# Compact statistics for the norms behind attention, and the last adapter in two halves

**Trace summary.** How to read it: one execution, slowest core, us unless ns; L and a number is a source line. 1 busy time by engine, 2 the same in 40 slices (tenths; PEclk the granted TensorE clock), 3 DMA queues, 4 the chain that set the end, 5 groups by cost and what they waited for, 6 DMA issues and landing times.

```text
span 792.1 us, 11062 instructions
## 1 busy us (share of the span) xinstructions
PE 729.1 (92%) x3918; PEld 422.2 (53%) x3918; DVE 562.0 (71%) x653; ACT 502.3 (63%) x850; POOL 146.7 (19%) x135
## 2 busy tenths in 40 slices
PE   7797999999999999999999798999997898898984
PEld 5655334434344444444434276777775675676762
DVE  4486688888988888889981337466578667879673
ACT  4553678778777877777776735355555655456551
POOL 4266102020111100000057148202020011001010
PEclk9999899999999999999999899999998999899996
DMA  5799592634628362420133013100000000000001
GB/s 166 173 288 257 191 294 85 119 98 142 138 82 214 99 143 56 135 49 12 29 108 75 28 47 106 46 10 0 1 1 0 1 0 5 23 1 0 27 1 53
DMA packets 43013, 65.40 MB, mean 83 GB/s; under 512 B 22632, under 2 KB 24936, under 8 KB 39336
## 3 DMA queue, kind: packets, MB, share of 16 engines
q1 hardware_dynamic: 42960, 64.71, 29.9%
HBM read 44.83 MB, written 19.53 MB: 81 GB/s over the span
## 4 chain that ended last, share of the span: by engine, by line
PE 72%; DVE 11%; ACT 6%; issue 4%; DMA 3%; POOL 2%; SPq 2%; ACTq 0%; DVEq 0%; POOLq 0%
PE ps L1724 18%; PE ps L1740 15%; PE ps L350 9%; PE ps L352 8%; PE ps L351 8%; PE ps L1679 7%; DVE neg_max L1355 2%; PE ps L1702 2%; DVE std L1432 2%; PE ps L1823 1%; DMA q_st<-max_parts 1%; PE ps L1882 1%; DVE amax L1502 1%; DVE ht L1516 1%; SPq L580 1%
## 5 line engine op out<-in xcount | busy, mean ns | idle before, releaser
L1355 DVE TENSOR_REDUCE neg_max<-ps 128x1 f32<-128x1024 f32 x256 | 301.0, 1219 | 63.8 <-PE ps L1679 63.5
L1087 ACT ACTIVATE probs<-ps 128x512 f32<-128x512 f32 x512 | 264.8, 605 | 72.0 <-PE ps L1724 72.0
L1724 PE MATMUL ps<-q_st,k_st 50*128 50x512 f32 x384 | 146.5, 457 | 7.4 <-ACT probs L1087 5.8
L1740 PE MATMUL ps<-probs,v_aug 128*17 128x512 f32 x1024 | 138.5, 613 | 0.7 <-ACT probs L1087 0.7
L1724 PEld LDWEIGHTS ps<-q_st,k_st 50*128 50x128 f32 x384 | 65.3, 187 | 119.7 <-ACT probs L1087 106.6
L1679 PE MATMUL ps<-k_st,q_st 48*128 48x512 f32 x384 | 117.7, 445 | 3.2 <-DMA k_st<-d_im 2.8
L1679 PEld LDWEIGHTS ps<-k_st,q_st 48*128 48x128 f32 x384 | 53.4, 188 | 16.9 <-DVE neg_max L1355 5.9
L350 PE MATMUL ps<-up_hi,n_hi 128*128 128x512 f32 x128 | 56.3, 440 | 4.2 <-DVE ht L1492 4.1
L350 PE MATMUL ps<-n_hi,ffn_hi 128*128 128x512 f32 x128 | 55.7, 435 | 0.8 <-issue 0.8
L1470 DVE TENSOR_TENSOR gf<-act_sb,ps 128x512 f32<-128x512 f32 x32 | 21.9, 684 | 47.0 <-ACT act_sb L1174 46.8
L1432 DVE RECIPROCAL std<-std 128x512 f32<-128x512 f32 x12 | 40.2, 3351 | 17.3 <-ACT std L1148 17.3
(11 more groups left out here) (193 smaller groups left out, 1166.8 us busy)
## 6 DMA issues: line engine op xcount, KB each, us to landing
hyp_w<-in_hyp SPq DMA_DIRECT2D x16, 1024.0 KB, 6.9
d_im<-qk_sb SPq DMA_DIRECT2D x24, 256.0 KB, 6.1
k_st<-d_im SPq DMA_DIRECT2D x12, 384.0 KB, 8.4
q_st<-d_im SPq DMA_DIRECT2D x10, 384.0 KB, 5.8
d_im<-qk_sb SPq DMA_DIRECT2D x24, 128.0 KB, 2.8
d_im<-qk_more SPq DMA_DIRECT2D x12, 256.0 KB, 3.7
unit_raw<-in_ffn SPq DMA_DIRECT2D x8, 384.0 KB, 4.3
x_t<-in_x SPq DMA_DIRECT2D x4, 512.0 KB, 5.6
```

The lines of the kernel that those rows point to most:

```text
L1087: nc.scalar.activation(probs[:, score_slot(m)], ps[:, ST_BANK + m % 3, :], ACT.Exp, scale=SCALE).then_inc(exp_done, 1)
L1355: nc.vector.tensor_reduce(neg_max[:, u % 2, col:col + 1], ps[:, bank:bank + 2, :].rearrange("p h x -> p (h x)"), axis=AX.X, op=ALU.max, ne ...
L1724: nc.tensor.matmul(ps[:, ST_BANK + m % 3, :], k_st[slot][to, key:key + P], q_st[slot][to, at:at + CH], start=True, stop=True).then_inc(st_ ...
L1740: last = nc.tensor.matmul(ps[32 * j:32 * j + HD + 1, AV_BANK, :], v_aug[:, quad // NQ * KT + kt, quad % NQ * JH + j, :], probs[:, score_sl ...
```

**Timings so far.**

| what | value |
| --- | --- |
| time, median of 3 runs | 796.02 us (792.11 to 798.87) |
| profiled execution, time / span | 793.85 us / 792.1 us |
| TensorE busy in the span | 729.1 us (92%) |
| VectorE busy | 562.0 us (71%) |
| ScalarE busy | 502.3 us (63%) |
| GpSimd busy | 146.7 us (19%) |
| TensorE busy, 720 to 760 us | 36.92 of 40 us, granted clock 0.96 |
| TensorE busy, 760 us to the end | 18.77 of 33 us, granted clock 0.80 |

**Task.**

```python
# layer 0: attention, then SwiGLU, each on a conditioned RMS norm
x = x + a_alpha * _attention(_ada_rmsnorm(x, t, attn_gamma_w, attn_beta_w), W_q, W_k, W_v, W_o)
x = x + f_alpha * _swiglu(_ada_rmsnorm(x, t, ffn_gamma_w, ffn_beta_w), gate_w, hidden_w, out_w, out_b)
# layer 1: layer norm with a conditioned bias
out = (input - mean) * rsqrt(var + EPS) * weight + bias
x = (out + tar_bias) * weight + bias
# layer 2: RMS norm, GELU gate, product with quantised rows and ternary weights
h = x * (scale * rsqrt(mean(x * x) + EPS))
val, gate = split(h @ up_w.T)
x = act_quant(val * gelu(gate)) @ weight_quant(down_w).T + x
# layer 3: adapter whose weights depend on the conditioning vector
x = x + relu(x @ Wd_b.T + bd) @ Wu_b.T + bu
```

**Change tried.** The statistics of the twelve norms S, V and R take a compact form. Eight products with 32 columns of the matrix of equal entries put the means of four blocks of 128 tokens into four groups of 32 partitions, 128 columns wide; they read the squares themselves, so the addition of the halves is gone. Root and reciprocal work on 128x128. A new step (SB, VB, RB) then spreads the roots over all partitions and 512 columns with four products with a selection matrix, and VectorE reads the result from PSUM. The steps' places in the list are set anew. Behind the last pair of products the steps stand in a hand-written list; the last chunk's adapter runs in two halves of 256 tokens, with its first product's two high parts ahead of the wait for the low part; and once the SwiGLU output banks are free, the small products rotate over four PSUM banks in place of two. The tile sqs serves as dnf too.

```diff
-NORM = ("N1", "N2", "N3", "W W1", "W2", "W3", "S S1", "S2", "S3", "S4", "S5")
-NORM_AT = {1: (0, 1, 1, 3, 3, 3, 4, 4, 5, 5, 5),
-           2: (0, 0, 1, 3, 3, 3, 4, 4, 4, 5, 5),
-           3: (0, 0, 0, 1, 2, 2, 3, 4, 4, 6, 6)}
-
-LAYER = ("E2", "M M1", "M2", "M3", "V V1", "V2", "V3", "V4", "V5", "R R1", "R2", "R3", "R4", "R5")
-LAYER_AT = {0: (-2, -1, -1, -1, 0, 1, 2, 3, 3, 4, 4, 5, 5, 5),
-            1: (-2, -1, -1, -1, 0, 0, 1, 2, 2, 3, 3, 5, 6, 6),
-            2: (-1, 0, 0, 0, 1, 1, 1, 2, 2, 4, 4, 5, 5, 5),
-            3: (-1, 0, 1, 1, 2, 2, 3, 4, 4, 5, 5, 5, 6, 6)}
+NORM = ("N1", "N2", "N3", "W W1", "W2", "S S1", "S2", "SB S3", "S4", "S5")
+NORM_AT = {1: (0, 1, 1, 3, 3, 4, 4, 5, 5, 5),
+           2: (0, 0, 1, 3, 3, 4, 4, 5, 5, 5),
+           3: (0, 0, 0, 1, 2, 3, 3, 4, 6, 6)}
+
+LAYER = ("E2", "M M1", "M2", "V V1", "V2", "VB V3", "V4", "R R1", "R2", "RB R3", "R4", "R5")
+LAYER_AT = {0: (-2, -1, -1, 0, 0, 1, 2, 3, 3, 4, 5, 5),
+            1: (-2, -1, -1, 0, 0, 1, 2, 3, 3, 4, 5, 5),
+            2: (-1, 0, 0, 1, 1, 2, 2, 4, 4, 5, 5, 5),
+            3: (-1, 0, 1, 2, 2, 3, 4, 5, 5, 6, 6, 6)}
...
+LAST_PARTS = 2
...
+    return out[:out.index(("U", NCH - 1, tiles - 1, 1)) + 1] + last_steps()
+
+
+def last_steps():
+
+    p, c = NCH - 2, NCH - 1
+    return [("Z", c, 0), ("D", c, 1), ("Q", c, 3), ("X2", p, 0), ("L", p, 0), ("L1", p, 0),
+            ("L2", p, 0), ("T", c, 2), ("Q1", c, 3), ("Z", c, 1), ("D", c, 2), ("T", c, 3),
+            ("Y", p, 0), ("Y1", p, 0), ("X1", c, 0), ("X2", c, 0), ("D", c, 3), ("Z", c, 2),
+            ("Z", c, 3), ("X1", c, 1), ("X2", c, 1), ("L", c, 0), ("L1", c, 0), ("L2", c, 0),
+            ("L", c, 1), ("L1", c, 1), ("L2", c, 1), ("Y", c, 0), ("Y1", c, 0), ("Y", c, 1),
+            ("Y1", c, 1)]
...
-        std = place("std", [P, CH], F32)
+        std = place("std", [P, P], F32)
+        sel = place("sel", [P, JH, P], F32)
...
+        out_read = steps.index(("E1", NCH - 1))
+        misc_banks, misc_freed, used = [], [], {6: -2, 7: -1}
+        for n, (st, _, free) in enumerate(misc):
+            if 4 not in used and steps.index(st) > out_read:
+                used[4], used[5] = -2, -1
+            bank = min(used, key=used.get)
+            last = used[bank]
+            misc_banks.append(bank)
+            misc_freed.append(misc[last][2] if last >= 0 else
+                              (y_out, 2 * NCH) if bank < 6 else None)
+            used[bank] = n
...
-                        nc.scalar.activation(std[:], ps[:, misc_bank(stat), :], ACT.Sqrt,
+                        nc.scalar.activation(std[:], ps[:, misc_bank(stat), 0:P], ACT.Sqrt,
                                              bias=eps[:, e:e + 1]).then_inc(std_done, 1)
...
-                        nc.scalar.activation(dn_hi[:], ps[:, misc_bank(("L", c)), :], ACT.Relu,
+                        nc.scalar.activation(dn_hi[:, to],
+                                             ps[:, misc_bank(("L", c, st[2])), to], ACT.Relu,
                                              bias=vecs[:, V_BD, 0:1]).then_inc(dn_hi_done, 1)
...
-                def sum_squares(st_next):
-                    dve.wait_ge(sq_done, root_n[st_next] + 1)
-                    dve.wait_ge(stat_ready, stat_n[st_next]) if stat_n[st_next] else None
-                    nc.vector.tensor_tensor(sqs[:], sq[:, 0], sq[:, 1],
-                                            ALU.add).then_inc(sqs_done, 1)
-
                 def scaled(stat, dst):
 
                     n = root_n[stat]
-                    dve.wait_ge(rstd_done, n + 1)
+                    spread = ps[:, misc_bank((stat[0] + "B", stat[1])), :]
+                    dve.wait_ge(spread_ready, n + 1)
                     nc.vector.tensor_tensor(dst, x_t[:, :, cs(stat[1])],
-                                            std[:].unsqueeze(1).broadcast_to([P, KD, CH]),
+                                            spread.unsqueeze(1).broadcast_to([P, KD, CH]),
                                             ALU.mult).then_inc(scaled_done, 1)
...
-                        dve.wait_ge(dnf_done, c + 1)
-                        nc.vector.tensor_tensor(dn_lo[:], dnf[:], dn_hi[:].bitcast(F32),
+                        dve.wait_ge(dnf_done, n + 1)
+                        nc.vector.tensor_tensor(dn_lo[:, to], dnf[:, to],
+                                                dn_hi[:, to].bitcast(F32),
                                                 ALU.subtract).then_inc(dn_lo_done, 1)
...
-                    elif kind in ("S", "M", "V", "R"):
+                    elif kind == "M":
                         dst = take_misc(st)
-                        pe.wait_ge(sqs_done, stat_n[st] + 1)
+                        pe.wait_ge(sqs_done, c + 1)
                         nc.tensor.matmul(dst, mean_w[:], sqs[:], start=True,
                                          stop=True).then_inc(stat_ready, 1)
+                    elif kind in ("S", "V", "R"):
+                        dst = take_misc(st)
+                        pe.wait_ge(sq_done, root_n[st] + 1)
+                        for g in range(JH):
+                            for k in range(KD):
+                                last = nc.tensor.matmul(
+                                    dst[32 * g:32 * g + 32, 0:P], mean_w[:, 0:32],
+                                    sq[:, k, g * P:(g + 1) * P], start=k == 0,
+                                    stop=k == KD - 1)
+                        last.then_inc(stat_ready, 1)
+                    elif kind in ("SB", "VB", "RB"):
+                        dst = take_misc(st)
+                        pe.wait_ge(rstd_done, root_n[kind[0], c] + 1)
+                        for g in range(JH):
+                            last = nc.tensor.matmul(dst[:, g * P:(g + 1) * P], sel[:, g], std[:],
+                                                    start=True, stop=True)
+                        last.then_inc(spread_ready, 1)
...
-                        pe.wait_ge(o4_hi_done, o4_n["X1", c] + 1)
-                        pe.wait_ge(o4_lo_done, o4_n["X1", c] + 1)
-                        three(pe, dst, [(wd_hi[:, b, k], wd_lo[:, b, k], o4_hi[:, k], o4_lo[:, k])
-                                        for k in range(KD)]).then_inc(l1_ready, 1)
+                        to = part_cols(st)
+                        pe.wait_ge(o4_hi_done, o4_n[("X1", c, st[2])] + 1)
+                        for k in range(KD):
+                            nc.tensor.matmul(dst[:, to], wd_hi[:, b, k], o4_hi[:, k, to],
+                                             start=k == 0, stop=False)
+                            nc.tensor.matmul(dst[:, to], wd_lo[:, b, k], o4_hi[:, k, to],
+                                             start=False, stop=False)
+                        pe.wait_ge(o4_lo_done, o4_n[("X1", c, st[2])] + 1)
+                        for k in range(KD):
+                            last = nc.tensor.matmul(dst[:, to], wd_hi[:, b, k], o4_lo[:, k, to],
+                                                    start=False, stop=k == KD - 1)
+                        last.then_inc(l1_ready, 1)
...
-                        pe.wait_ge(dn_lo_done, c + 1)
+                        to = part_cols(st)
+                        pe.wait_ge(dn_lo_done, part_no(st) + 1)
                         for f in range(KD):
                             fs = slice(f * P, (f + 1) * P)
-                            three(pe, take_misc(st, f), [
-                                (wu_hi[:, b, fs], wu_lo[:, b, fs], dn_hi[:], dn_lo[:])
+                            three(pe, take_misc(st, f)[:, to], [
+                                (wu_hi[:, b, fs], wu_lo[:, b, fs], dn_hi[:, to], dn_lo[:, to])
                             ]).then_inc(l2_ready, 1)
```

More of the change, by code:

```diff
@@ L114, in schedule, with chain @@
     behind = [[] for _ in range(len(slots) + NJ)]
-    def chain(c, begin, kinds, places):
+    def chain(c, begin, kinds, places, part=()):
         for group, at in zip(kinds, places):
-            behind[min(begin + at, len(behind) - 1)] += [(kind, c) for kind in group.split()]
+            behind[min(begin + at, len(behind) - 1)] += [(kind, c, *part)
+                                                         for kind in group.split()]
     for c in range(NCH):
@@ L138, in schedule @@
     for c in range(NCH):
-        chain(c, first["U", c] + 2 * tiles + 4, ADAPTER, ADAPTER_AT[c])
+        chain(c, first["U", c] + 2 * tiles + 4, ADAPTER, ADAPTER_AT[c], (0,))
     out = [(kind, 0) for kind in " ".join(NORM).split()] + [(NORM[0], 1)]
@@ L145, in schedule @@
         out += steps
-    return out
+    return out[:out.index(("U", NCH - 1, tiles - 1, 1)) + 1] + last_steps()
[7 more added lines that the diff above has]
+            ("Y1", c, 1)]
 def max_items():
@@ L231, in build @@
         w1_lo = place("w1_lo", [P, KD, 3 * D], F32R)
-        sel = place("sel", [P, JH, P], F32)
         cond = place("cond", [NCOND, B], F32)
@@ L319, in build @@
         g_hi = place("g_hi", [P, 3, CH], F32R)
-        dnf = place("dnf", [P, CH], F32)
```

(97 more changed lines are left out.)

**Forecast.** Behind attention TensorE was taken to bound most of the time, except where a chunk's norm chain or the kernel's end left it idle. Sum: 796 - 4 (norms) - 8 (end) = 784 us, range 774 to 795 us.

**After the run.** The kernel now needs 1.2% less time.

| | time, median | ratio to before | 95% interval |
| --- | --- | --- | --- |
| before, same comparison | 794.07 us (4 runs) | | |
| after | 783.77 us (780.09 to 786.66, 4 runs) | 0.9875 | 0.983 to 0.992 |

The account below looks back on a forecast made before the run.

Parts of the forecast that it names:

- 4 us for the norms: Norms behind attention: shorter VectorE reciprocals take off about 12 us, extra TensorE products add about 8.5; net about -4 us.
- 8 us for the end: Serial chain at the kernel's end, 19.5 us: splitting the last adapter and reordering steps give net about -8 us.
- The last adapter in two overlapping halves: End of the kernel: the last adapter takes 10.3 us; in halves about 5 us remain, a gain near 5.
- The new order: End of the kernel: the last tile's transposes no longer wait behind chunk 2's adapter, counted as 3 us.
- four reciprocals on the chain of waits: Norms on VectorE: each reciprocal 2.4 us shorter, square addition gone (some 0.5 us); four times, about 12 us off.
- Twelve norms: TensorE: statistic and spread together 1.86 us against 1.14 each; about 8.5 us added, most where TensorE is the limit.

**Why the prediction hit the time, and where it went wrong.**

**The main cause of the outcome is the new end.** With the new end alone, and all norms as before, the kernel took 784.14 us against 792.08, ratio 0.9912, and from the last tile's GELU to the end 27.3 us in place of 34.8. The compact norms alone made it slower: 796.09 us, ratio 1.0066.

The prediction said 784 us and 783.77 us were measured. It took 12 us off 796 us, the median of three runs of before: 4 us for the norms and 8 us for the end. The second term was right; the first was not. In the comparison that was timed the kernel before took 794.07 us, so 9.9 us came off and not 12: part of the agreement is the starting value.

**The end, 8 us: right, its two parts mis-sized.** From the GELU of the last tile's first half to the end the kernel before took 34.8 us, and four kernels with the new end 26.1 us (the kernel after), 27.3 us (the new end alone), 27.6 us (after with the first norm in full form) and 27.7 us (after with doubled spreads): 7.1 to 8.7 us less.
- The last adapter in two overlapping halves was to gain near 5 us: from the end of the last tile's addition to the end of the last output addition, it gained 7.2, from 11.4 to 4.2 us. The prediction left out TensorE's clock. In the kernel before, no product ran from 778 to 780 us, and from 780 us on the clock was granted at 0.50, 1.2 GHz, so the adapter's twelve products took some 0.43 us each. After, TensorE had work from the other half, and the clock was at full in the whole adapter. Filler products in the kernel before kept the clock at 1.00 and shortened its adapter to 8.9 us: 2.5 us are the clock's. With the new order but one whole adapter it took 8.1 us, so the halves themselves give 3.8 us. The 0.8 us between 8.9 and 8.1 go with the first product's high parts, which no longer wait for the subtraction (1.24 us on the chain of the kernel before, absent from the chain with the adapter whole); this was not timed alone. The Trainium skill, TensorE: Matmul & The Clock Gate, What's actually happening, says that the array gets half its clock pulses after it has stood idle; the filler run agrees, with 0.50 in the kernel before and 1.00 with fillers.
- The new order was to give 3 us: from the GELU of the last tile's first half to the last tile's addition to x_t it gave 2.2 us in the kernel after (20.5 to 18.3), and 0.8 us with the new end alone (19.7). The difference is again the clock: with the new end alone it was granted at 0.50 from about 766.6 to 770 us, ahead of the adapter, and it fell there too in the two further kernels with this end (19.9 us each); in the kernel after, and with the adapter whole (18.3 us too), it stayed at 1.00 there. The last stores take 0.7 to 0.8 us longer (2.8 to 3.5 and 3.6 us).

**The norms, 4 us: wrong.** The step that failed is that four reciprocals on the chain of waits, 2.4 us shorter each and with the additions gone, take about 12 us off. The compact norms alone, with their steps' new places, made the kernel 2 to 8 us slower.
- In the middle stretch, from the first SiLU to the last tile's GELU, three kernels with full norms took 296.8, 296.9 and 296.1 us, and four with compact norms 294.8, 297.0, 296.3 and 295.3: on average 0.7 us less, no more than they scatter. VectorE's busy time there fell from 203.2 to 170.9 us. The chain showed which wait was the last, not what its removal would give. Behind the four reciprocals on it TensorE next started at 527.3, 598.6, 673.4 and 691.5 us, and there it had stood still for 0.4, 1.8, 2.2 and 2.9 us, 7.3 us in all: by the trace, shorter chains could give at most that, and what the clock lost behind it, at these places, and not 12 us. TensorE's waits in this stretch before (L350 are the large products, L1823 the statistics, L1890 the way back of the quantised tiles),

```profile
PE ps L1890 <- ACT ytok L1216: 6.5, 5, 2.9
PE ps L350 <- DVE ht L1492: 4.1, 2, 2.2
PE ps L1823 <- DVE sqs L1387: 4.0, 2, 2.7
PE ps L350 <- ACT g_hi L1180: 3.5, 1, 3.5
PE ps L1823 <- DVE x_t L1526: 3.4, 1, 3.4
...
PE ps L350 <- DVE g_lo L1476: 0.4, 1, 0.4
```

and after (us in all, times, longest; L364, L1886 and L1963 are the same three, L1895 the spreads, L1879 layer 1's mean, which before is in L1823):

```profile
PE ps L1895 <- DVE std L1480: 4.7, 3, 2.2
PE ps L1963 <- ACT ytok L1271: 4.1, 4, 1.6
PE ps L364 <- DVE g_lo L1524: 4.0, 3, 2.4
PE ps L1886 <- ACT sq L1162: 3.0, 2, 2.1
PE ps L1886 <- ACT up_raw L1243: 1.5, 1, 1.5
PE ps L1879 <- DVE sqs L1534: 1.0, 1, 1.0
```

  Statistics waited 4.0 + 3.4 = 7.4 us before; after, statistics and spreads wait 4.7 + 3.0 + 1.5 + 1.0 = 10.2 us. So part of the wait moved, as each norm now goes through TensorE's queue twice.
- Twelve norms were to add about 8.5 us of TensorE time, most of it where TensorE is the limit: the size was right, 7.4 us more for eleven norms, but the price was not. With the spreads doubled, another 9.1 us of products, the middle stretch still took 294.5 us. All other products there took 270.3 - 17.1 = 253.2 us before at clock 0.97, 274.1 - 24.5 = 249.6 us after at 0.98, and 278.5 - 33.2 = 245.3 us with doubled spreads at 1.00; times the clock, all three come to about 245 us. In the profiled pair TensorE's idle time there fell by 5.9 us (26.5 to 20.7), the other products became 3.6 us shorter with the clock, and the norms' own products took 7.4 us of that back: 2.0 us were left. With doubled spreads idle time and clock gave way again. So neither the time given back on VectorE nor the time added on TensorE shows in the length of this stretch; what does set it was not settled.
- The first norm, which I counted as a gain like the others, costs. Its steps stand between attention's last products and exponentials. Three kernels with it compact took 54.1, 55.4 and 54.9 us from the last maximum to the first SiLU, four with it in full form 52.3, 49.2, 50.9 and 52.5 us: 3.6 us more on average, in single executions. Putting it back in full form in the kernel after, the one direct test, gave back 1.6 us of the stretch (54.1 to 52.5). From the start of its root to the first use of the normed chunk the time grew from 6.6 to 8.8 us, ScalarE stood 2.4 us in front of attention's last exponentials, and TensorE up to 3.3 us behind them. The full form took ScalarE's wait away; the totals (ratio 0.9854 against 0.9875) are too close to say what it is worth.

**What stays open.** The stretches add up to less than was timed: the end about -7.6 us, the first norm +3.6, the middle -0.7, in all -4.7 us, while the comparison says -9.9 us (-6 to -13.5). In the profiled pair 3.6 us came from attention, which the change does not touch; over eight kernels that part took 404.2 to 409.0 us. Against the kernel before as it was timed later (792.08 us in 29 runs), the kernel after is 8.3 us faster and not 9.9. The two parts timed alone (0.9912 and 1.0066) do not multiply to 0.9875 either. So that the sum met the median to 0.3 us is partly chance: the starting value was 2 us high, and the rest of the miss on the norms was made up for by something that no run here explains.

**What to carry to other kernels.**

A small form of a statistic frees one engine and adds a turn in another's queue; count that turn by the queue's wait at that place, and look first at a norm that stands in front of work of the engine in between, as ScalarE's exponentials here. At the end of a kernel, where each step waits for the one before, split the last unit so that its halves overlap: here TensorE's clock was then at full in the last unit, though just ahead of it the clock still fell to 0.50 in three of the four kernels with the new end. A chain of waits names the last wait; before its whole length is entered into a sum, look how long the busiest engine stood still at the end of it.

**What the runs showed of the hardware.**

Products added in gaps can leave a stretch as long as it was: with 9.1 us of doubled spreads it took 294.5 us, as the clock went from 0.98 to 1.00 and other products became 4.3 us shorter (249.6 to 245.3). These are single executions, but the clock follows the added products over all eight kernels: 0.97 in the three with full norms behind attention (268.9 to 270.3 us of TensorE work in the stretch), 0.98 in the four with compact ones (274.1 to 275.3) and 1.00 with doubled spreads (278.5). For the kernel as a whole a gain or a loss is not shown: its ratio to before, 0.9941, is not told apart from 0.9875.

Products with 32 columns of weights into four groups of partitions overlap: one norm's 16 records of 128 columns took 7.7/11 = 0.70 us, while 8 records of the same length with 128 columns of weights took 12.6/11 = 1.15 us. The Trainium skill, TensorEngine Tiling (Array Packing), Key Properties, says that tiles of the array work independently and can run in parallel; the trace agrees, with 0.70 us for twice as many records.
